# Where in the batch the row statistics of the next inputs are made

**Profiler page.** How to read it: one execution, slowest core, us unless ns; L and a number is a source line. 1 busy time by engine, 2 the same in 40 slices (tenths; PEclk the granted TensorE clock), 3 DMA queues, 4 the chain that set the end, 5 groups by cost and what they waited for, 6 DMA issues and landing times.

```text
span 1792.6 us, 31795 instructions
## 1 busy us (share of the span) xinstructions
PE 1703.8 (95%) x10074; PEld 918.3 (51%) x10074; DVE 1417.2 (79%) x2293; ACT 1283.0 (72%) x3653; POOL 538.2 (30%) x821
## 2 busy tenths in 40 slices
PE   8999999999999999999999999889999999999997
PEld 5233334333333433333333342225899999999997
DVE  7998999999999999999999999997344444444442
ACT  5999999999999999999999999996111111111111
POOL 3331252352343225235223422213122222222222
PEclk9999999999999999999999999999999999999999
DMA  8546226414712721551371163419222222222221
GB/s 231 139 121 183 66 70 158 129 40 123 187 47 62 198 72 52 158 154 40 102 187 51 51 172 75 154 52 326 67 37 35 36 37 35 38 35 35 36 37 27
DMA packets 128247, 172.90 MB, mean 96 GB/s; under 512 B 14496, under 2 KB 105760, under 8 KB 128128
## 3 DMA queue, kind: packets, MB, share of 16 engines
q1 hardware_dynamic: 113152, 150.51, 30.8%
q0 software_dynamic: 14144, 20.44, 6.6%
q10 hardware_dynamic: 832, 0.53, 0.1%
HBM read 117.96 MB, written 53.47 MB: 96 GB/s over the span
## 4 chain that ended last, share of the span: by engine, by line
ACT 40%; PE 30%; DVE 20%; issue 7%; DMA 2%; POOL 1%; SPq 0%; POOLq 0%; DVEq 0%; ACTq 0%
ACT w_all L934 37%; DVE negmax L1114 14%; PE scores L1507 14%; PE scores L1520 13%; ACT w_all L879 1%; ACT parts L870 1%; DVE resid L1009 1%; DMA out<-row_t,gate_token 1%; PE spare L1497 1%; DVE rz L1100 1%; PE scores L732 1%; PE spare L593 1%; DVE x L1025 1%; DVE stats L1133 1%; DVE stats L1143 0%
## 5 line engine op out<-in xcount | busy, mean ns | idle before, releaser
L934 ACT ACTIVATE w_all<-scores,negmax 128x512 f32<-128x512 f32 (+1 forms) x1664 | 1128.9, 778 | 19.9 <-DVE negmax L1114 15.4
L1114 DVE TENSOR_REDUCE negmax<-scores 128x2 f32<-128x1024 f32 (+1 forms) x832 | 1001.9, 1215 | 53.8 <-PE scores L732 47.4
L732 PE MATMUL scores<-q_stack,w_all 128*128 128x512 bf16 (+1 forms) x1664 | 532.9, 385 | 42.1 <-ACT w_all L934 34.3
L934 ACT ACTIVATION_READ_ACCUMULATOR w_all<-scores,negmax 128x1 f32 (+1 forms) x1664 | 495.2, 298 | 0.0
L745 PE MATMUL acc<-w_all,vz 128*32 128x512 f32 (+1 forms) x3328 | 443.7, 605 | 0.0
L732 PEld LDWEIGHTS scores<-q_stack,w_all 128*128 128x128 bf16 (+1 forms) x1664 | 136.8, 99 | 575.2 <-ACT w_all L934 514.6
L1553 ACT ACTIVATE projections<-scores 128x512 f32<-128x512 f32 x142 | 84.8, 597 | 445.8 <-PE scores L1507 440.2
L1337 POOL TENSOR_TENSOR vz<-w_all,rz 128x68 f32<-128x68 f32 (+1 forms) x416 | 124.5, 299 | 776.3 <-DVE rz L1100 751.0
L1507 PEld LDWEIGHTS scores<-row_t,q_stack 128*128 128x128 f32 x2272 | 264.4, 192 | 7.0 <-issue 2.0
L1507 PE MATMUL scores<-row_t,q_stack 128*128 128x128 f32 x2272 | 265.6, 275 | 1.9 <-DVE row_t L1580 1.9
L1520 PE MATMUL scores<-room,projections 128*128 128x256 f32 x1136 | 256.8, 379 | 0.0
(11 more groups left out here) (215 smaller groups left out, 1048.9 us busy)
## 6 DMA issues: line engine op xcount, KB each, us to landing
w_all<-k_parts SPq DMA_DIRECT2D x248, 200.1 KB, 3.5
w_all<-in_w SPq DMA_DIRECT2D x16, 1024.0 KB, 10.0
q_stack<-q_parts SPq DMA_DIRECT2D x248, 64.0 KB, 3.3
k_parts<-parts SPq DMA_DIRECT2D x42, 300.0 KB, 2.9
w_all<-in_ctx_t SPq DMA_DIRECT2D x7, 1601.0 KB, 7.1
parts<-routed SPq DMA_DIRECT2D x71, 129.0 KB
q_parts<-parts SPq DMA_DIRECT2D x14, 384.0 KB, 3.9
routed<-pad_row SPq DMA_DIRECT2D x8, 645.0 KB
```

The costliest lines, as they stand in the source:

```text
L732: mm = pe.matmul(scores[0:r, 2 * (u % SLOTS) + j % 2, :], k_stacks[g][:, j, lt * P:lt * P + r], q_stack[:, g, j, :], start=True, stop=True)
L934: act.activation(probs[0:r, s % RING, j, :], scores[0:r, 2 * (u % SLOTS) + j % 2, :], ACT.Exp, bias=negmax[0:r, u % 4, j % 2:j % 2 + 1], a ...
L1114: dve.tensor_reduce(negmax[0:r, u % 4, :], scores[0:r, 2 * (u % SLOTS):2 * (u % SLOTS) + 2, :], AX.X, ALU.max, negate=True).then_inc(negma ...
```

**Starting point.**

| | before |
|---|---|
| median time | 1795.29 us |
| profiled execution: time / span | 1794.36 / 1792.6 us |
| TensorE, VectorE, ScalarE busy | 95%, 79%, 72% of the span |
| negated maxima, VectorE, x832 | 1001.9 us, mean 1215 ns |
| exponentials, ScalarE, x1664 | 1128.9 us, mean 778 ns |
| statistics of x rows ahead (L1143), x28 | 11.7 us, mean 416 ns |
| aggregates of them (L1147), x28 | 2.4 us, mean 150 ns |
| shares of the chain that ended last | ScalarE 40%, TensorE 30%, VectorE 20%, issue 7% |

**Computes.**

```python
x = x + tanh(g_xattn[0]) * xattn(layernorm(x), ctx, ctx, Wq, Wk, Wv, Wo)
x = x + tanh(g_ffn[0]) * ffn(layernorm(x), router_w, w1, w2)

# xattn: 16 heads of 16, 512 queries against 1601 keys
attn = einsum('bhnc,bhlc->bhnl', qh * scale, kh)
attn = softmax(attn, axis=2)                      # over the queries n
attn = attn / sum(attn, axis=-1, keepdims=True)   # then over the keys l
out = einsum('bhnl,bhlc->bhnc', attn, vh)
...
# layernorm: (x - mean) / sqrt(var + 1e-5), over the 256 columns of a row
# ffn: softmax router, the 2 best of 8 experts, 256 -> 1024 (gelu) -> 256
```

**Change tried.** The statistics of x rows that are loaded ahead (batches 2 to 7) are made in steps 43 to 46 of the batch that loads them, and aggregated in its step 47. Those of batch 1, loaded before the first batch, stay where they were. The load and GpSimd's centring and scaling stay in their steps.

```diff
--- before.py
+++ after.py
@@ -109,6 +109,7 @@
 OUT = 9
 STATS_X = (7, 11, 12, 13)
 CENTRE_X = 17
+STATS_AHEAD = (43, 44, 45, 46)
 
 
 class Iteration:
@@ -1135,14 +1136,24 @@
                         wait_apart(dve, stats2_done, b * NT, passed_dve)
                         for t in range(NT):
                             dve.bn_aggr(mv2[:, t, :], stats2[:, t, :]).then_inc(mv2_ready, 1)
-                    if p == 0 and it.next and s in STATS_X:
+                    if p == 0 and b == 0 and s in STATS_X:
 
                         t = STATS_X.index(s)
                         if t == 0:
                             dve.wait_ge(x_loaded, (b + 2) * 16)
                         dve.bn_stats(stats1[:, t, :], x_in[:, t, :]).then_inc(stats_done, 1)
-                    if p == 1 and it.next and s == CENTRE_X - 1:
+                    if p == 1 and b == 0 and s == CENTRE_X - 1:
                         wait_apart(dve, stats_done, (b + 2) * NT, passed_dve)
+                        for t in range(NT):
+                            dve.bn_aggr(mv1[:, t, :], stats1[:, t, :]).then_inc(mv_ready, 1)
+                    if p == 1 and it.ahead and s in STATS_AHEAD:
+
+                        t = STATS_AHEAD.index(s)
+                        if t == 0:
+                            dve.wait_ge(x_loaded, (b + 3) * 16)
+                        dve.bn_stats(stats1[:, t, :], x_in[:, t, :]).then_inc(stats_done, 1)
+                    if p == 1 and it.ahead and s == STATS_AHEAD[-1] + 1:
+                        wait_apart(dve, stats_done, (b + 3) * NT, passed_dve)
                         for t in range(NT):
                             dve.bn_aggr(mv1[:, t, :], stats1[:, t, :]).then_inc(mv_ready, 1)
                     if it.tail and s == ROUTE and p == 0:
```

**Estimate beforehand.** The prediction took VectorE to pace steps 7 to 16, with ScalarE capping the gain, and ScalarE to be full in steps 43 to 47. Sum: 1795.3 - 6.7 + 0.6 = 1789.2 us, range 1785 to 1794 us.

**After the run.** Run time stayed within half a per cent, down by 0.34%.

The changed kernel takes 1789.60 us (median of 6 runs, 1787.53 to 1791.12) against 1795.68 us (6 runs, 1794.12 to 1796.88): ratio 0.9966, 95% interval 0.9953 to 0.9979, 6.1 us faster.

A forecast was written before the change was run, and what follows sets the result against it.

The forecast's parts named there:

- VectorE is on the chain in steps 7 to 13: Steps 7 to 16: the chain of waits runs on VectorE; the four statistics are 1.40 us of it a batch.
- ScalarE limits what comes back: From 652 to 683 us ScalarE is busy 29.88 of 31.00 us, leaving 1.12 us to close up, about 1.1 a batch.
- The aggregates of step 16 give nothing: Step 16: the four aggregates, 0.35 us, stand where the chain has passed to ScalarE, so their removal gains nothing.
- The new place costs 0.1 us a batch: Steps 43 to 47: most added work is hidden in VectorE's idle time; 0.1 us a batch allowed, 0.6 us in all.
- The strongest rival: Steps 43 to 47: three-unit ring, late maxima delay exponentials, 1.75 us a batch; 1802 us; slower by over 0.2%, chance 0.06.

**Why the prediction was right in its sum and wrong in one step.**

**The main cause.** A batch of attention is 52 steps, and VectorE copies the accumulators in steps 2, 15, 28 and 41; the time from one such copy to the next is called a stretch here. Four statistics of x rows stood on VectorE in steps 7 to 13, where VectorE sets the pace. Taking them out made the stretch from step 2 to step 15 shorter, 36.85 instead of 37.79 us, in each of six batches: 0.94 x 6 = 5.6 us. With the same work put back there, and still done in the new place, the kernel took 1796.69 us against 1796.34 for the one before: the gain is just that work's absence from those steps. The predicted time was 1789.2 us, the measured one 1789.60.

**VectorE is on the chain in steps 7 to 13: right.** The four statistics were read off the chain at 1.40 us a batch. Three of them, 1.07 us on the chain, are the whole gain of 0.94: with only those of steps 11, 12 and 13 moved the stretch already took 36.86 to 36.87 us and the kernel 6.6 us less than before.

**"ScalarE limits what comes back": this step failed.** The prediction took the gain as ScalarE's 1.12 us without work in steps 7 to 16, about 1.1 us a batch. It came to 0.94, so the term was 0.16 too large, and the engine that took back the rest was another. TensorE was the cap: its work had been hidden just behind VectorE's, and once the statistic of step 7 was gone, the chain ran on TensorE from step 3 to step 10 without a gap. It took back the whole 0.33 us of that statistic: with that one alone moved, the stretch stayed at 37.79 to 37.80 us. With half the output projection taken off TensorE, the changed kernel's stretch fell from 36.85 to 36.42 us, the other kernel's from 37.79 to 37.68, so the move was then worth 1.26 us, more than the 1.12 that ScalarE was to allow. ScalarE still had 36.85 - 35.67 = 1.18 us idle in the shorter stretch, all of it before step 12. In steps 12 to 15 it does set the pace (busy 8.77 of 8.77 us), but it took back at most the last 0.04 us there.

An engine's idle time over a window that is longer than the disputed steps could not tell this. From 652 to 683 us TensorE was busy 28.73 of 31.00 us, less than ScalarE. Two shorter windows of the same trace of the kernel before, steps 7 to 10 and steps 11 to 15 (length, busy us of PE, PEld, DVE, ACT, POOL, clock, DMA), show where its idle time lay:

```profile
652.00:664.35 12.35, 12.35 (x68) 5.30 (x68) 12.33 (x18) 12.18 (x37) 1.21 (x4) 1.00 0.01 2
664.35:679.40 15.05, 13.97 (x70) 3.81 (x68) 15.05 (x29) 14.11 (x42) 7.32 (x13) 1.00 0.06 21
```

Around the first statistic TensorE had no idle time at all, around the other three 1.08 us. The ends of its matmuls are modelled in the profile, so this row is a sign; the halved projection is the proof. The section "Optimization Strategy" of the page "Perfetto Trace Analysis" of the Trainium skill says that a kernel can have several regimes in which the most-contended engine changes. This trace agrees, and the regimes are short: TensorE for about 18 us after the change (642 to 660 us), VectorE for 7, then ScalarE.

**The aggregates of step 16 give nothing: right.** The chain had left VectorE there. With the three statistics moved and the aggregates left, steps 15 to 28 took 37.66 us, as in the kernel that made none at all (before, 37.63 to 37.65).

**The new place costs 0.1 us a batch: too cautious, it costs nothing.** Steps 41 to 2 took 37.93 us before and after, while VectorE's busy time in them rose from 34.07 to 34.98 us. With the work left out altogether they took the same as with it in both places, 37.96 to 37.97 us in both. The strongest rival, a ring too short to absorb a late maximum, so that every added piece would land on ScalarE, did not come about. The pieces of about 0.3 us fall into steps with waits for scores of 0.2 to 0.4 us, and ScalarE is not made to wait.

**The sum.** Predicted 6.7 - 0.6 = 6.1 us, measured 6.1 us; the stretches account for 5.6. That the two agree to a tenth is luck: the two size errors, 0.16 too much gain and 0.1 too much cost a batch, nearly cancel, and the half microsecond that the stretches do not account for fills what is left. It is well inside the interval of the gain (3.8 to 8.4 us), and nothing here settles where it comes from; the dips of the clock told below, 1.2 to 1.6 us each within attention, are a candidate.

**What to carry to other kernels.**

Read the price of moving work from the chain of waits at the steps it leaves and at those it goes to: the same 1.4 us was worth 0.94 in one place and 0 in another. Then ask which engine is second there, in windows as short as the steps in question: the gain ends where that engine takes over, and a piece beside its dense steps may give nothing while an equal piece three steps on gives all. Equal instructions that recur each batch make rulers: the time between two of their starts repeated to 0.01 or 0.02 us, so 0.1 us a batch could be told apart where whole runs scatter by 3 us and more. Compare a stretch that no variant changes as well: it moved by 0.03 us between executions.

**What the runs showed of the hardware that had not been expected.**

The granted clock of TensorE dips for a few microseconds in nearly identical work, at other places from run to run, and each dip costs one to three microseconds. Such dips lie behind most of an odd pair of numbers: the two profiled spans differ by only 3.3 us, though attention ended 7.0 us earlier (the aggregates of the last batch start at 1231.17 instead of 1238.19). Windows of busy time across the change of batch 6 to 7, before, then after:

```profile
1086.00:1092.00 6.00, 5.13 (x20) 1.11 (x24) 3.40 (x4) 4.76 (x14) 1.45 (x3) 0.72 0.88 210
```

```profile
1080.00:1086.00 6.00, 5.01 (x26) 1.12 (x26) 4.42 (x5) 5.50 (x18) 1.57 (x3) 1.00 0.82 206
```

In the profiled execution of before the clock was 0.72 there, eight accumulating matmuls took 1.77 us instead of 1.06, and the stretch from step 41 to step 2 took 38.25 us instead of 37.02: 1.23 of the 7.0 us. Between attention and the experts it went the other way. Windows, before, then after:

```profile
1255.00:1262.00 7.00, 4.50 (x26) 4.27 (x27) 1.18 (x1) 0.00 (x0) 2.67 (x3) 0.76 0.63 232
1262.00:1275.00 13.00, 11.21 (x92) 10.40 (x91) 5.96 (x9) 2.39 (x4) 0.00 (x0) 1.00 0.17 42
```

```profile
1255.00:1262.00 7.00, 5.86 (x26) 5.46 (x27) 1.82 (x4) 0.00 (x0) 0.00 (x0) 0.50 0.18 45
1262.00:1275.00 13.00, 12.48 (x84) 11.84 (x84) 4.34 (x7) 2.39 (x4) 0.00 (x0) 0.89 0.07 20
```

After, TensorE had been idle for 2.50 and for 3.67 us between blocks of transposes, and ran at 0.50 of the clock, the 1.2 GHz level, where before it had 0.76. The 18 transposes ahead of the experts took 4.10 us instead of 2.18, and the first 32 matmuls of an expert 5.85 instead of 3.84. Of the lead of 7.0 us, 6.2 were left when these transposes could start, 5.0 when these matmuls started and 3.0 when they ended; what took the part ahead of the transposes is open. The section "Part 1: The HAM clock gate (the "warmup" mystery)" of the page "TensorE: Matmul & The Clock Gate" of the Trainium skill has the array at 1.2 GHz in its idle state and at 2.4 GHz in its busy one; matmuls at 0.50 that take 1.5 to 1.9 times as long, start to end of the group, agree. In the kernel that makes the statistics in both places a dip to 0.85 over 11.6 us made one stretch of steps 15 to 28 take 39.28 us, where its neighbours took 37.66:

```profile
528.39:540.00 11.61, 10.06 (x49) 3.13 (x49) 9.65 (x20) 10.04 (x29) 10.29 (x14) 0.85 0.30 98
```

One profiled execution of each of eight kernels is on record. Within attention such a dip stands in the kernel before, in the same with the output projection halved, in the one with the work in both places, and twice in the one with only the first statistic moved: the stretch then took 38.24 to 38.25 us (steps 41 to 2, batch 6) or 39.22 to 39.28 us (steps 15 to 28). None stands in the changed kernel, in the same with the projection halved, without the statistics, or with three of them moved. At the start of the experts it is not so divided: the first 32 matmuls took 5.59 to 5.85 us in three of these last four and in one of the first four, and 3.84 us in the others. Whether the change makes such dips rarer was not settled by these runs.
